# Second attention: the first batch in halves, an order of its own for the first two batches, norms as one operation, unread products ahead

### Which function is being tuned?

```
x = x + tanh(g_xattn[0]) * attention0(layernorm(x), ctx)       # one head
x = x + tanh(g_ffn[0])   * top2_of_12_experts(layernorm(x))    # 8 with weights, 4 that return their input
x = x + tanh(g_xattn[1]) * attention1(layernorm(x), ctx)       # 16 heads of 16: the change is here
x = x + tanh(g_ffn[1])   * fp8_linear(layernorm(x))            # one scale for all of layernorm(x)
# x: (8, 256, 256) f32, ctx: (8, 120, 128) f32
# layernorm(x) = (x - mean) / sqrt(var + 1e-5) along the last axis
# attention1: q = x @ Wq + bq; softmax(q k^T / 4) v for 16 heads of 16, then @ Wo + bo
```

### What does the change do?

The first batch goes through normalising, transposes, queries and scores in two halves of 128 tokens. The first turns of the pipeline, which fill it, are written out on each engine in an order of their own. Semaphores of this part count halves. Centring and scaling become one ScalarE operation, `x * rstd + (-mean * rstd)`, here and before the last stage, with the product `-mean * rstd` made on GpSimd. Ahead of the first batch TensorE runs fourteen products whose results nobody reads.

```diff
+        BOTH, FIRST, SECOND = slice(0, U), slice(0, 1), slice(1, U)
+        def rows_of(us):
+            return slice(us.start * P, us.stop * P)
...
+            def inverse(rstd_t, var_t, less_t, out_sem, units):
+                own.mark(pool.tensor_tensor(rstd_t, var_t, half[:, 0:rstd_t.shape[1]], ALU.pow))
+                own.settle()
+                pool.tensor_tensor(less_t, less_t, rstd_t, ALU.mult).then_inc(out_sem, units)
+
+            def root2(b, us=BOTH):
+                pool.wait_ge(var2_ok, 2 * b + us.stop)
+                inverse(rstd2[:, b % 2, us], var2[:, b % 2, us], less2[:, b % 2, us], rstd2_ok, us.stop - us.start)
 
             def root3(b):
                 pool.wait_ge(var3_ok, b + 1)
-                pool.tensor_tensor(rstd3[:, b % 2, :], var3[:, b % 2, :], half[:], ALU.pow).then_inc(rstd3_ok, 1)
+                inverse(rstd3[:, b % 2, :], var3[:, b % 2, :], less3[:, b % 2, :], rstd3_ok, 1)
...
-            for t in range(B + 4):
+            fetch(0, 0)
+            fetch(0, 1)
+            fetch(1, 0, (0,))
+            root2(0, FIRST)
+            fetch(1, 0, (1,))
+            root2(0, SECOND)
+            fetch(1, 1)
+            values_of(1)
+            fetch(2, 0)
+            root2(1)
+            split_keys(1)
+            fetch(2, 1)
+            for t in range(3, B + 4):
...
-            def centre2(b):
...
+            def norm2(b, us=BOTH):
+                act.wait_ge(rstd2_ok, 2 * b + us.stop)
+                wait(act, xt_done, 2 * (b - 1))
+                for u in range(us.start, us.stop):
                     ins = nc.scalar.activation(xq2[:, b % 2, u, :], x_sb[:, cols(2 * b + u, D)], ACT.Identity,
-                                               bias=less2[:, b % 2, u:u + 1])
...
+                                               scale=rstd2[:, b % 2, u:u + 1], bias=less2[:, b % 2, u:u + 1])
+                ins.then_inc(xn2_ok, us.stop - us.start)
...
-            for t in range(B + 4):
-                if 0 <= t - 4:
-                    centre3(t - 4)
+            mask_keys(0)
+            for us in (FIRST, SECOND):
+                norm2(0, us)
+                copy_xT2(0, us)
+                copy_q(0, us)
+            copy_max(0)
+            exp_of(0, 0, 0)
+            exp_of(0, 0, 1)
+            norm2(1)
+            exp_of(0, 1, 0)
+            exp_of(0, 1, 1)
+            copy_xT2(1)
+            mask_keys(1)
+            copy_q(1)
+            copy_values(0, 0)
+            copy_values(0, 1)
+            norm2(2)
+            for t in range(3, B + 4):
...
-                if t < B:
-                    centre2(t)
...
+            for us in (FIRST, SECOND):
+                combine(0, us.start)
+                stats2(0, us.start)
+                spread2(0, us)
+            for p, us in enumerate((FIRST, SECOND)):
+                low_q(0, us)
+                maxima(0, 0, p)
+            combine(1, 0)
+            stats2(1, 0)
+            maxima(0, 1, 0)
+            maxima(0, 1, 1)
+            split_max(0)
+            combine(1, 1)
+            stats2(1, 1)
+            spread2(1)
+            for u in range(U):
+                combine(2, u)
+                stats2(2, u)
+            for t in range(3, B + 5):
...
+            for _ in range(14):
+                pe.matmul(two[3][0:LK, 0:NB * LK], sel[:, 0, :], sel[:].rearrange("p j k -> p (j k)"), start=True, stop=True,
+                          skip_group_check=True)
+            for u, us in enumerate((FIRST, SECOND)):
+                transpose_x(0, us)
+                queries(0, us)
+                scores(0, u)
+            transpose_max(0)
+            scores_by_key(0, 0)
+            scores_by_key(0, 1)
+            transpose_x(1)
+            queries(1)
+            values(0, 0, 0)
+            values(0, 0, 1)
+            for t in range(2, B + 3):
```

More of the change, by code:

```diff
@@ L310, in build @@
             "xz_in xz_used xgT_done xh_ok xl_ok h_done th_ok gate_ok g_done gh_ok gl_ok y_done y_kept")
-        (x2_ok, st2_ok, var2_ok, rstd2_ok, xc2_ok, xn2_ok, xt_done, xt_ok, q_done, q_ok, ql_ok, kp_ok, know_ok, v_ok,
+        (x2_ok, st2_ok, var2_ok, rstd2_ok, xn2_ok, xt_done, xt_ok, q_done, q_ok, ql_ok, kp_ok, know_ok, v_ok,
          sel_ok, s_done, max_ok, nmx_ok, nt_done, nmT_ok, st_done, e_ok, pv_done2, vT_ok, w_done, o_ok, ot_done, oT_ok,
-         bo_ok, wo_done, x3_ok, var3_ok, rstd3_ok, xc3_ok, xn3_ok, amax_ok) = sems(
-            "x2_ok st2_ok var2_ok rstd2_ok xc2_ok xn2_ok xt_done xt_ok q_done q_ok ql_ok kp_ok know_ok v_ok sel_ok "
+         bo_ok, wo_done, x3_ok, var3_ok, rstd3_ok, xn3_ok, amax_ok) = sems(
+            "x2_ok st2_ok var2_ok rstd2_ok xn2_ok xt_done xt_ok q_done q_ok ql_ok kp_ok know_ok v_ok sel_ok "
             "s_done max_ok nmx_ok nt_done nmT_ok st_done e_ok pv_done2 vT_ok w_done o_ok ot_done oT_ok bo_ok wo_done "
-            "x3_ok var3_ok rstd3_ok xc3_ok xn3_ok amax_ok")
+            "x3_ok var3_ok rstd3_ok xn3_ok amax_ok")
         (red_ok, red_done, scale_ok, scale2_ok, one2_ok, bfn_ok, wf8_ok, yq_ok, ym_ok, ye_ok, yt_ok, y8_ok, y8_done, y8T_ok, acc_done,
@@ L503, in _, with fetch @@
                 gather(n)
-            def fetch(b, u):
+            def fetch(b, u, ks=(0, 1)):
                 wait(pool, x2_ok, 2 * (b - 2) + u + 1)
-                for k in range(2):
+                for k in ks:
                     t = (2 * b + u) + k * TILES
@@ L510, in fetch @@
                         ap=pos_i[:, t:t + 1], axis=0)).then_inc(y_here[b % 2][u], 16)
-            def root2(b):
-                pool.wait_ge(var2_ok, b + 1)
-                pool.tensor_tensor(rstd2[:, b % 2, :], var2[:, b % 2, :], half[:], ALU.pow).then_inc(rstd2_ok, 1)
+            def inverse(rstd_t, var_t, less_t, out_sem, units):
[5 more added lines that the diff above has]
+                inverse(rstd2[:, b % 2, us], var2[:, b % 2, us], less2[:, b % 2, us], rstd2_ok, us.stop - us.start)
             def root3(b):
                 pool.wait_ge(var3_ok, b + 1)
-                pool.tensor_tensor(rstd3[:, b % 2, :], var3[:, b % 2, :], half[:], ALU.pow).then_inc(rstd3_ok, 1)
+                inverse(rstd3[:, b % 2, :], var3[:, b % 2, :], less3[:, b % 2, :], rstd3_ok, 1)
             def split_keys(b):
@@ L710, in _, with copy_xT2 @@
                 pair(i)
-            def centre2(b):
-                act.wait_ge(var2_ok, b + 1)
-                wait(act, xt_done, b - 1)
-                for u in range(U):
+            def norm2(b, us=BOTH):
+                act.wait_ge(rstd2_ok, 2 * b + us.stop)
+                wait(act, xt_done, 2 * (b - 1))
+                for u in range(us.start, us.stop):
                     ins = nc.scalar.activation(xq2[:, b % 2, u, :], x_sb[:, cols(2 * b + u, D)], ACT.Identity,
-                                               bias=less2[:, b % 2, u:u + 1])
[L720 to L733, removed]
+                                               scale=rstd2[:, b % 2, u:u + 1], bias=less2[:, b % 2, u:u + 1])
+                ins.then_inc(xn2_ok, us.stop - us.start)
+            def copy_xT2(b, us=BOTH):
+                act.wait_ge(xt_done, 2 * b + us.stop)
+                wait(act, q_done, 2 * b)
+                at = rows_of(us)
+                nc.scalar.activation(xT2[:, :, at], bank[0].rearrange("p (c s) -> p c s", c=C)[:, :, at],
+                                     ACT.Copy).then_inc(xt_ok, us.stop - us.start)
             def mask_keys(b):
@@ L742, in mask_keys, with copy_q @@
                 ins.then_inc(know_ok, 1)
-            def copy_q(b):
-                act.wait_ge(q_done, b + 1)
+            def copy_q(b, us=BOTH):
+                act.wait_ge(q_done, 2 * b + us.stop)
                 wait(act, st_done, 2 * (b - 1))
+                at = rows_of(us)
                 for m in range(C):
-                    ins = nc.scalar.activation(qh[:, b % 2, m, :], bank[0][:, m * S:(m + 1) * S], ACT.Identity,
+                    ins = nc.scalar.activation(qh[:, b % 2, m, at], bank[0][:, m * S:(m + 1) * S][:, at], ACT.Identity,
                                                bias=bq1_sb[:, m:m + 1])
-                ins.then_inc(q_ok, 1)
+                ins.then_inc(q_ok, us.stop - us.start)
             def copy_max(b):
@@ L771, in copy_oT @@
                 nc.scalar.activation(oT[:].rearrange("p c s -> p (c s)"), bank[1][:], ACT.Copy).then_inc(oT_ok, 1)
[L773 to L778, removed]
             def norm3(b):
                 act.wait_ge(rstd3_ok, b + 1)
-                act.wait_ge(xc3_ok, b + 1)
                 for u in range(U):
                     t = cols(2 * b + u, D)
-                    ins = nc.scalar.activation(xn_sb[:, t], xn_sb[:, t], ACT.Copy, scale=rstd3[:, b % 2, u:u + 1])
+                    ins = nc.scalar.activation(xn_sb[:, t], x_sb[:, t], ACT.Identity, scale=rstd3[:, b % 2, u:u + 1],
+                                               bias=less3[:, b % 2, u:u + 1])
                 ins.then_inc(xn3_ok, 1)
@@ L809, in _ @@
```

(53 more changed lines are left out.)

### What did one profiled run look like?

One profiled execution on the slowest core, in us unless ns is written; L12 is line 12 of the kernel. 1 busy time (PEld: TensorE's weight loads), 2 busy tenths in 40 slices (PEclk: granted clock), 3 DMA queues, 4 the chain that ended last, 5 costly groups with the idle time before them and its releaser, 6 DMA issues.

```text
span 438.1 us, 9159 instructions
## 1 busy us (share of the span) xinstructions
PE 357.7 (82%) x2931; PEld 275.0 (63%) x2932; DVE 266.4 (61%) x656; ACT 236.2 (54%) x480; POOL 160.6 (37%) x196
## 2 busy tenths in 40 slices
PE   2889998968999999999997057796966999885385
PEld 1678887436888888888886035464654666552132
DVE  1649876745556566544447436486665687734894
ACT  2478985313555555555553042575756687634463
POOL 4386788022233222222302783324415111000570
PEclk9989999958999999999999565898989799969555
DMA  6994113101334343222321321101001000000022
GB/s 199 339 423 175 49 56 106 34 24 49 97 96 132 92 131 100 71 73 72 84 62 49 84 72 37 49 1 50 23 28 49 1 1 2 4 0 1 0 96 96
DMA packets 17367, 34.04 MB, mean 78 GB/s; under 512 B 3605, under 2 KB 9258, under 8 KB 16314
## 3 DMA queue, kind: packets, MB, share of 16 engines
q1 hardware_dynamic: 12874, 23.47, 14.9%
q0 software_dynamic: 3600, 9.53, 8.2%
q10 hardware_dynamic: 864, 0.66, 0.6%
HBM read 24.33 MB, written 9.31 MB: 77 GB/s over the span
## 4 chain that ended last, share of the span: by engine, by line
PE 63%; ACT 9%; DVE 9%; issue 8%; DMA 5%; POOL 3%; another core or an unknown queue 2%; SPq 0%; ACTq 0%; DVEq 0%
PE two L1482 13%; PE two L1563 5%; PE two L1599 5%; PE two L1470 4%; PE two L1471 4%; PE two L1472 4%; PE two L1642 4%; PE two L1501 4%; DMA wl<-in_wmoe 2%; PE two L1492 2%; PE two L1579 2%; PE two L1349 1%; POOL wl L472 1%; ACT vT L766 1%
## 5 line engine op out<-in xcount | busy, mean ns | idle before, releaser
L499 POOL DMA_INDIRECT xg<-xn_d,slot_i x39 | 37.4, 958 | 110.2 <-PE two L1492 94.4
L1063 DVE SCALAR_TENSOR_TENSOR gate<-th,two 128x512 f32<-128x512 f32 x39 | 26.8, 688 | 42.5 <-ACT th L679 42.5
L1146 DVE TENSOR_REDUCE nm<-two 128x8 f32<-128x960 f32 x32 | 35.5, 1152 | 24.9 <-PE two L1579 15.7
L1470 PE MATMUL two<-wh,gh 128*128 x156 | 47.3, 303 | 0.2
L1471 PE MATMUL two<-wl,gh 128*128 x156 | 44.1, 283 | 0.0
L1472 PE MATMUL two<-wh,gl 128*128 x156 | 44.1, 282 | 0.0
L679 ACT ACTIVATE th<-two 128x512 f32<-128x512 f32 x39 | 23.3, 598 | 35.4 <-PE two L1482 35.4
L1501 PE MATMUL two<-ident,gate 128*128 128x128 f32 x156 | 41.8, 271 | 0.1
L761 ACT ACTIVATE pT<-two 120x1024 f32<-120x1024 f32 x32 | 31.0, 1024 | 17.7 <-PE two L1599 17.7
L472 POOL TENSOR_TENSOR wl<-wl,wh 128x512 fp32r<-128x512 f32 x28 | 35.1, 1273 | 7.9 <-ACT wh L622 7.9
L1482 PE MATMUL two<-wl,xh 128*128 x78 | 37.7, 483 | 0.0
(11 more groups left out here) (233 smaller groups left out, 920.9 us busy)
## 6 DMA issues: line engine op xcount, KB each, us to landing
wl<-in_wmoe SPq DMA_DIRECT2D x8, 1024.0 KB, 15.4
y_d<-y_sb SPq DMA_DIRECT2D x39, 128.0 KB
xn_d<-xq SPq DMA_DIRECT2D x8, 256.0 KB, 2.0
xz<-xn_d SPq DMA_DIRECT2D x8, 256.0 KB, 2.7
out_x<-of SPq DMA_DIRECT2D x8, 256.0 KB, 2.0
x_sb<-in_x SPq DMA_DIRECT2D x1, 1024.0 KB, 7.9
x_sb<-in_x SPq DMA_DIRECT2D x1, 768.0 KB, 4.6
xg<-xn_d,slot_i POOLq DMA_INDIRECT x39, 3.2
```

The source lines that it names most:

```text
L499: pool.indirect_dma_start(xg[:, n % 2, :], None, xn_d, bass.IndirectOffsetOnAxis(ap=slot_i[:, n:n + 1], axis=0)).then_inc(gathered[n % 2], 16)
L1063: dve.scalar_tensor_tensor(gate[:, k, :], th[:], 1.0, bank[2 + k][:], ALU.add, ALU.mult).then_inc(gate_ok, 1)
L1146: dve.tensor_reduce(nm[:, u, 2 * HG * p:2 * HG * (p + 1)].rearrange("p (j h) -> p j h", j=2), src.rearrange("p j (h k) -> p j h k", k=LK), ...
L1470: pe.matmul(dst, gh[:, k, a], wh[:, bass.ds(w, D)], start=c == 0, stop=False)
```

### What were the times without the change?

| | before |
|---|---|
| time, median of 3 runs | 440.52 us (440.35 to 441.38) |
| profiled execution, its own time | 439.91 us |
| span of the profile | 438.1 us |
| PE busy | 357.7 us (82%) |
| DVE busy | 266.4 us (61%) |
| ACT busy | 236.2 us (54%) |
| POOL busy | 160.6 us (37%) |
| granted TensorE clock, mean of the span | 0.882 |
| stretch 246 to 261 us: PE busy, granted clock | 4.87 us, 0.56 |
| stretch 261 to 281 us: PE busy, granted clock | 13.24 us, 0.66 |
| stretch 281 to 295 us: PE busy, granted clock | 12.93 us, 1.00 |

### What was expected?

The prediction took a chain of handovers, with no engine full, to set the pace from 246 to 280.4 us. It summed 440.5 - 3.7 (fill) - 0.4 (centring) + 0.4 (last batch) = 436.8 us, range 432.0 to 440.3.

### Faster or slower?

Change in run time: +0.82%.

The changed kernel takes 444.81 us (median of 26 runs, 439.72 to 447.78), the kernel before 440.25 us (median of 26 runs, 437.24 to 445.91). The ratio, taken over the fast runs alone, is 1.0082, 95% interval 1.0055 to 1.0109: 2.4 to 4.8 us slower, where 3.7 us faster was forecast. The profiled execution of the changed kernel was a long one, 447.58 us with a span of 445.8 us. Of the 7.7 us between its span and that of the kernel before, 2.8 us lie ahead of the changed part: the first combine, VectorE's first addition of the experts' results to `x`, is at 248.81 us instead of 246.00, in stages whose code is the same. In the other six traces it is at 247.09 to 249.76 us, latest of all without the unread products, so the runs tie this shift to no part of the change.

The account below looks back on a forecast made before the run.

Parts of the forecast that it names:

- the first batch's scores by key would come earlier: In the fill, with the first batch in halves: its scores by key at about 264 instead of 272.8 us.
- the time of the second batch's first scores: End of the fill: 276 to 278 instead of 280.4 us, a gain of 2.5 to 4.5 us, say 3.7.
- the chain stays sparse: TensorE in the fill: handovers leave it sparsely used, so a clock raised by the unread products shortens little; no size given.
- I count little: Fill: the gain expected if the fourteen unread products raise the clock and shorten the queries; no figure given.
- the fourteen unread products cost nothing: Ahead of the first batch: they run while TensorE would idle and end before the first transposes, costing nothing.
- leaving out the centring: Later batches: ScalarE loses 0.9 us of centring twice per batch, but hardly 0.1 us per batch comes out.
- The multiply and the longer norm in the last batch: Last batch: root, multiply and a single operation of about 1.1 us in a row, 0.3 to 0.4 us longer.
- the three long turns would stay: Three later batches taking 18 us rather than 14, beside the same gathers, should stay; the main uncertainty.
- strongest way to the other side: Halves' handovers and delays of 1.5 to 3 us eat the gain, a fourth batch takes 18 us: 442 us; slower overall 0.08.

### Why was the prediction wrong?

Times in this part are counted from the first combine, VectorE's first addition of the experts' results to `x` in the second attention; the fill is the stretch from there to the second batch's first scores by query.

Main cause of the measured outcome: the new order of the first two batches. Before, TensorE did the second batch's transposes and queries ahead of the first batch's maxima transpose; the change moved them, and ScalarE's and VectorE's work for that batch, behind the first batch's scores by key and exponentials. From the first scores by key to the second batch's first scores the kernel before took 7.7 us, the changed kernel 16.2 us. With the old order put back, and halves, norms and unread products kept, it was 8.0 us, and the kernel took 436.18 us instead of 444.81, a ratio to the kernel before of 0.9953 (0.9918 to 0.9989) instead of 1.0082 (1.0055 to 1.0109). The fill is 2.4 us longer than before the change (36.8 us, 34.4 before; 29.1 with the old order put back). The next step, to the second batch's maxima, is 1.7 us longer (9.4 us, 7.7 before), and the last batch 0.2 us: together 4.3 of the 4.6 us between the medians. Of these the 1.7 us do not go with the order, as the step took 9.6 us with the old order put back too; their cause is open. In both traces of the changed kernel VectorE began the second batch's maxima only 0.9 to 1.0 us after the last of a row of gather issues had ended, though the scores were there; no run tested that. The two profiled executions also differ by 2.8 us ahead of the changed part and by 1.5 us in three long turns, which no run ties to the change.

Step by step:

- That the first batch's scores by key would come earlier, by 8 to 9 us, was right in kind. They came 6.2 us earlier; the halves gave about 3 us of that, since with the batch whole and all else as changed they were 2.8 us later. Counted from the first combine as before, they started at 266.6 us where 264 was forecast: each half's queries ran at the low clock (2.07 us; with the old order put back, where the full clock still held, the first half's took 1.16 us).
- The step that failed is the time of the second batch's first scores: "its scores must wait for them, so I place them at 276 to 278 instead of 280.4". I saw that the second batch's norm, transposes, queries and copies would follow the exponentials and sized the stretch from scores by key to that batch's scores at 12 to 14 us. It measured 16.2 us, so that those scores came at 282.8 on the clock of before: 2.4 us lost where 3.7 us had been counted as a gain. Of the 4.8 to 6.8 us by which they missed the forecast, 2.6 come from the first batch's step and the rest from this one. Three things were left out. On ScalarE the second batch's norm stands behind two exponentials (what it needs was there at 271.46 us of the trace, it ran at 273.37) and the copy of its transposes behind the other two (transposed at 275.8, copied at 278.03). The first half of the scores by key (2.1 us, 1.25 at the full clock), the queries (3.16 us, 1.99 at the full clock) and the products with values (1.93 us, 1.07 at the full clock) ran wholly or mostly at the low clock, and 1.4 us between the second half of the scores by key and its exponentials stay unexplained. And I looked at the queries that stood ahead of the maxima transpose only as a delay of the first batch. Put back there, they held up that transpose by 2.6 us and brought the second batch's first scores forward by 7.7 us, since part of them ran while VectorE made the maxima and none of them stood behind the exponentials any more.
- That the chain stays sparse, so that little comes of a raised clock, was right: the mean granted clock over the fill was 0.59, and 0.61 before. The low clock is thus no difference between the two kernels, but its price in this fill is larger than "I count little" suggests. Filling TensorE's gaps with 28 further unread products raised it from 0.62 to 0.79 and shortened the fill by 3.3 us. What is left of that behind the fill is 0.6 us, so a higher clock does not by itself bring the time back. Nor does the clock explain the 9.4 us from the second batch's first scores to its maxima: its mean was 0.79 there, but in a second trace of the changed kernel the step took 10.2 us at 1.00. The clock was 0.91 in the 4 us from the first combine, where the fourteen unread products end, and 0.50 in each of the next five stretches of 4 us, in which TensorE was busy for 0.64 to 3.23 us. The Trainium skill, page "TensorE: Matmul & The Clock Gate", Part 1, "What's actually happening", says that "the default state is throttled, and activity releases the throttle"; the traces agree.
- That the fourteen unread products cost nothing was right: without them the kernel took 445.33 us, with them 444.81. They brought the full clock to 249 to 253 us, before the first half's queries. Whether they help a little stays open.
- That leaving out the centring would bring hardly 0.1 us per batch was right, and so was its reason, that ScalarE's second copy of values waits for TensorE's products anyway. In the turns without gathers the period was 13.9 to 14.0 us against 13.7 to 14.3, and with the one-operation norms alone the ratio was 1.0013 (0.9977 to 1.0048). There the second copy of values, which had followed without a gap, waited 0.75 us for the products, and ScalarE's idle time ahead of the copy of transposed x grew from 0.6 to 1.2 us (3.4 to 4.2 in the turns with gathers): the time went into waits. The 0.4 us that the sum took off for it are too few for these runs to show.
- The multiply and the longer norm in the last batch, forecast at 0.3 to 0.4 us, measured 0.2 us.
- That the three long turns would stay was right, and they were the spread I had named: 17.6, 18.7 and 18.7 us before, 18.5, 18.9 and 19.1 after, and 18.7, 19.0 and 18.8 in a second trace of the changed kernel. Their 1.5 us in the first two traces are not shown to come from the change: with the unread products taken out two of them took 16.9 us, and with the norms alone all three took 16.8 or 16.9.

The "strongest way to the other side" named 442 us, by handovers of the halves and a fourth long turn. Neither was it: the halves gained time in spite of their handovers, and a fourth long turn appeared only with the gaps filled. What decided was the order of the work on the engines. With the old order put back, the first batch's split maxima were ready at 265.96 us, but TensorE began their transpose at 268.53, when the second batch's queries, which stand ahead of it and began at 265.02, were nearly through. The Trainium skill, page "PSUM — Partial Sum Buffer", "Engine vs sequencer instructions", says that matmuls start and complete in program order; this trace agrees.

### What carries over to other kernels?

When the fill of a pipeline is written out by hand, check for each engine what it does while another one works on the current batch: in this kernel the next batch's transposes and queries had filled TensorE's wait for the maxima, and pulling the first batch's scores by key forward in front of them gained that step 0.5 us and cost the next batch 7.7. Judge a new order of the fill by the step at which the second batch is ready, not by the first result of the first batch. And split a change like this before measuring it: its halves were worth about 3 us, its order cost more than twice as much, and measured together they show only the loss.

### What did the runs show that I had not expected?

In each of the eight traces, the turns in which GpSimd issues four gathers around the transposes of x have a gap of 3.4 to 4.4 us ahead of ScalarE's copy of the transposed x; the other turns from the same part have 0.6 to 2.0 us there. Two timelines of such a turn; the changed kernel:

```profile
303.22 1.04 POOL L515 DMA_INDIRECT yg<-y_d,pos_i  x1 [0.16 <-issue]
...
305.28 0.66 PE L1590 MATMUL two<-ident,xq 128*128 128x128 f32 x4
...
307.08 0.95 POOL L515 DMA_INDIRECT yg<-y_d,pos_i  x1 [0.30 <-issue]
...
308.97 0.60 ACT L749 ACTIVATE xT<-two 128x512 f32<-128x512 f32 x1 [4.24 <-issue]
...
309.62 3.37 PE L1606 MATMUL two<-xT,wq_sb 128*128 128x256 f32 x8 [3.25 <-ACT xT L749]
```

and the kernel with the one-operation norms alone:

```profile
298.02 1.04 POOL L509 DMA_INDIRECT yg<-y_d,pos_i  x1 [0.16 <-issue]
...
300.07 0.66 PE L1534 MATMUL two<-ident,xq 128*128 128x128 f32 x4
...
301.88 0.95 POOL L509 DMA_INDIRECT yg<-y_d,pos_i  x1 [0.31 <-issue]
...
303.73 0.60 ACT L730 ACTIVATE xT<-two 128x512 f32<-128x512 f32 x1 [4.20 <-remote]
...
304.38 1.99 PE L1549 MATMUL two<-xT,wq_sb 128*128 128x256 f32 x8 [3.22 <-ACT xT L730]
```

The transposes that the copy waits for are recorded as ended 3.0 us before it, where in the turns without gathers the copy follows them within 0.1 us. But the copy starts 0.9 us after the last of the four gather issues has ended (307.08 + 0.95, 301.88 + 0.95). In all 25 such turns of the eight traces this distance is 0.9 to 1.1 us, whatever the length of the gap. The gap is the same; what follows is not. In one case the queries take 3.37 us at the low clock, in the other 1.99 us at the full clock, and the turn takes 18.5 or 16.8 us. Three such turns make up to 6 us between these traces, more than the change itself; the two traces of the changed kernel both had the long form three times. What holds ScalarE in the gap was seen, not tested, and stays open: no run moved the gathers. Packets of the queues that carry instructions are not what all these gaps have in common, as three of them have none (one each in the kernel before, with the norms alone, and with the gaps filled).
